# ELU of both graph attentions with the residual inside it: max(y, 0) + x first, the exponential part subtracted last

## What was changed

The sum with x is taken into the first VectorE operation, which now needs y and x and not ScalarE's result: `prT = max(y, 0) + x`. ScalarE's relu(1 - exp(y)) is subtracted last: `x = prT - lk`, on VectorE for attention 0 and for the last group of attention 1, on GpSimd for the other groups of attention 1. The number of operations and their tile sizes stay as they were. Since `lk` is now read by the last operation, ScalarE's next write to it (`attn_act_z`) waits for that one (`x_ready`) instead of for the ELU (`elu_ready`).

```diff
--- before.py
+++ after.py
@@ -255,7 +255,7 @@
 
 def attn_act_z(st, a, g):
     a.wait_ge(st["z_done"], g + 1)
-    need(a, st["elu_ready"], g)
+    need(a, st["x_ready"], g)
     a.activation(st["lk"][:, :], st["bank"][:, :], ACT.Copy).then_inc(st["z_ready"], 1)
 
 
@@ -311,10 +311,20 @@
         .then_inc(st["y_ready"], 1)
 
 
-def attn_dve_elu(st, v, g):
+def attn_dve_positive(st, v, src, const_ready, g):
+
+    settle(v, const_ready)
+    v.wait_ge(st["y_ready"], g + 1)
+    v.scalar_tensor_tensor(st["prT"][:, :], st["y"][:, :], 0.0, src, ALU.max, ALU.add)\
+        .then_inc(st["elu_ready"], 1)
+
+
+def attn_dve_negative(st, v, x, const_ready, g):
+
+    settle(v, const_ready)
+    v.wait_ge(st["elu_ready"], g + 1)
     v.wait_ge(st["yneg_ready"], g + 1)
-    v.scalar_tensor_tensor(st["prT"][:, :], st["lk"][:, :], -1.0, st["y"][:, :], ALU.mult, ALU.max)\
-        .then_inc(st["elu_ready"], 1)
+    v.tensor_tensor(x[:, cols(g)], st["prT"][:, :], st["lk"][:, :], ALU.subtract).then_inc(st["x_ready"], 1)
 
 
 def attn_pool_split(st, p, zero, g):
@@ -329,10 +339,12 @@
     p.tensor_tensor(part_of(st, 2), st["rest"][:, :, :], part_of(st, 1), ALU.subtract).then_inc(st["split_step"], 1)
 
 
-def attn_pool_residual(st, p, x, src, const_ready, g):
+def attn_pool_negative(st, p, x, const_ready, g):
     settle(p, const_ready)
     p.wait_ge(st["elu_ready"], g + 1)
-    p.tensor_tensor(x[:, cols(g)], src, st["prT"][:, :], ALU.add).then_inc(st["x_ready"], 1)
+    settle(p, const_ready)
+    p.wait_ge(st["yneg_ready"], g + 1)
+    p.tensor_tensor(x[:, cols(g)], st["prT"][:, :], st["lk"][:, :], ALU.subtract).then_inc(st["x_ready"], 1)
 
 
 def build(nc, A, out):
@@ -722,7 +734,7 @@
                 if i0 == N:
                     attn_pool_split(at1, p, zero, N - 1)
                 if live("attn1", i0, -1) and not last(i0):
-                    attn_pool_residual(at1, p, x, xe[:, i0 % 2, :], const_ready, i - 2)
+                    attn_pool_negative(at1, p, x, const_ready, i - 2)
                 if live("attn1", i0) and i0 != N:
                     attn_pool_split(at1, p, zero, i - 1)
                 if live("pool", i0):
@@ -1178,14 +1190,18 @@
                         for q in range(2):
                             h = slice(2 * q * P, 2 * (q + 1) * P)
                             xh = slice((N - 1) * GW + 2 * q * P, (N - 1) * GW + 2 * (q + 1) * P)
+                            v.wait_ge(at1["y_ready"], N + q)
+                            v.scalar_tensor_tensor(at1["prT"][:, h], at1["y"][:, h], 0.0, xe[:, i0 % 2, h], ALU.max,
+                                                   ALU.add).then_inc(at1["elu_ready"], 1)
+                        for q in range(2):
+                            h = slice(2 * q * P, 2 * (q + 1) * P)
+                            xh = slice((N - 1) * GW + 2 * q * P, (N - 1) * GW + 2 * (q + 1) * P)
+                            v.wait_ge(at1["elu_ready"], N + q)
                             v.wait_ge(at1["yneg_ready"], N + q)
-                            v.scalar_tensor_tensor(at1["prT"][:, h], at1["lk"][:, h], -1.0, at1["y"][:, h], ALU.mult,
-                                                   ALU.max).then_inc(at1["elu_ready"], 1)
-                            v.wait_ge(at1["elu_ready"], N + q)
-                            v.tensor_tensor(x[:, xh], xe[:, i0 % 2, h], at1["prT"][:, h], ALU.add)\
+                            v.tensor_tensor(x[:, xh], at1["prT"][:, h], at1["lk"][:, h], ALU.subtract)\
                                 .then_inc(at1["x_ready"], 1)
                     else:
-                        attn_dve_elu(at1, v, i - 2)
+                        attn_dve_positive(at1, v, xe[:, i0 % 2, :], const_ready, i - 2)
                 if attn0:
                     attn_dve_max(at0, v, i + 2)
                 if live("norm0", i0) and i0 != -LEAD["route"]:
@@ -1224,11 +1240,8 @@
                     measure(at0["norm"], 2, x_loaded, 16 * 3)
                     make_mask(2, 0)
                 if attn0:
-                    attn_dve_elu(at0, v, i + 2)
-                    settle(v, const_ready)
-                    v.wait_ge(at0["elu_ready"], i + 3)
-                    v.tensor_tensor(x[:, cols(i + 2)], x[:, cols(i + 2)], at0["prT"][:, :], ALU.add)\
-                        .then_inc(at0["x_ready"], 1)
+                    attn_dve_positive(at0, v, x[:, cols(i + 2)], const_ready, i + 2)
+                    attn_dve_negative(at0, v, x, const_ready, i + 2)
                 if run:
                     weigh(n + 4, i, 4)
                 if attn1 and i0 != N:
```

## What the kernel has to compute

```python
def _L0_gnn_ref(h, adj, W, a):          # _L1_gnn_ref is alike
    ...
    alpha = jax.nn.softmax(e, axis=-1)
    out = jnp.einsum('bij,bjd->bid', alpha, Wh)
    return jax.nn.elu(out)
...
x = x + _L0_gnn_ref(_layernorm(x, axis=-1), adj, L0_gnn_W, L0_gnn_a)
x = x + _L0_ffn_ref(_layernorm(x, axis=-1), ...)      # 6 experts, top 2
x = x + _L1_gnn_ref(_layernorm(x, axis=-1), adj, L1_gnn_W, L1_gnn_a)
x = x + _L1_ffn_ref(_layernorm(x, axis=-1), ...)      # 8 experts, top 2
```

## Baseline

| | before |
|---|---|
| median of 3 runs | 606.33 us (606.3 to 608.36) |
| profiled execution, its own time | 609.18 us |
| span of the profiled execution | 607.4 us |
| rounds with all stages live, one round to the next | about 25.6 us (SyncE's store of the routing weights at 245.40 and at 271.05) |
| PE busy over the span | 562.7 us (93%) |
| DVE busy | 452.5 us (74%) |
| ACT busy | 414.8 us (68%) |
| POOL busy | 232.0 us (38%) |
| busy from 200 to 300 us: PE, DVE, ACT, POOL | 96.37, 84.03, 76.49, 38.70 us |
| granted TensorE clock from 200 to 300 us | 1.00 |

### One profiled run, no edit

How to read it: one execution, slowest core, us unless ns; L and a number is a source line. 1 busy time by engine, 2 the same in 40 slices (tenths; PEclk the granted TensorE clock), 3 DMA queues, 4 the chain that set the end, 5 groups by cost and what they waited for, 6 DMA issues and landing times.

```text
span 607.4 us, 15121 instructions
## 1 busy us (share of the span) xinstructions
PE 562.7 (93%) x3858; PEld 463.6 (76%) x3859; DVE 452.5 (74%) x1653; ACT 414.8 (68%) x1101; POOL 232.0 (38%) x449
## 2 busy tenths in 40 slices
PE   7689999999999999999999999999878899999993
PEld 5556677777777677877777777777657799999993
DVE  3767878888788887888879888776555267777677
ACT  1246666877768687776877868867732368878783
POOL 6212214343343423344243342331332026666664
PEclk9889999999999999999999999999998599999998
DMA  8404315144150431505224052132020377777732
GB/s 210 101 19 139 107 52 157 35 125 126 34 156 18 138 103 53 156 1 155 80 76 156 1 155 65 41 106 91 16 71 0 98 229 230 228 224 218 220 117 69
DMA packets 78833, 66.45 MB, mean 109 GB/s; under 512 B 9916, under 2 KB 64460, under 8 KB 78796
## 3 DMA queue, kind: packets, MB, share of 16 engines
q1 hardware_dynamic: 65562, 60.60, 33.2%
q10 hardware_dynamic: 13234, 5.42, 3.3%
HBM read 61.57 MB, written 4.42 MB: 109 GB/s over the span
## 4 chain that ended last, share of the span: by engine, by line
PE 31%; DVE 18%; DMA 16%; issue 12%; ACT 11%; SPq 5%; POOL 4%; ACTq 1%; DVEq 1%; POOLq 0%
DMA x<-in_x 12%; PE bank L1685 5%; SPq L616 4%; PE wide L1685 4%; PE bank L1695 4%; PE wide L1695 4%; DMA w_scratch<-wrow 3%; ACT p_xn L119 3%; PE bank L1455 3%; PE bank L1468 2%; DVE h2w L1050 2%; DVE route_stats L87 2%; ACT h L799 2%; DVE at_prT L316 2%; ACT at_lk L283 1%
## 5 line engine op out<-in xcount | busy, mean ns | idle before, releaser
L1468 PE MATMUL bank<-w,h2w 128*128 128x128 f32 x768 | 104.5, 279 | 1.2 <-DVE h2w L1050 1.1
L1455 PE MATMUL bank<-h,w 128*128 128x512 f32 x192 | 99.0, 597 | 0.4 <-ACT h L804 0.2
L1468 PEld LDWEIGHTS bank<-w,h2w 128*128 128x128 f32 x768 | 94.8, 192 | 5.9 <-DVE h2w L1050 2.6
L799 ACT ACTIVATE h<-bank,b 128x512 f32<-128x512 f32 x96 | 66.3, 690 | 40.4 <-PE bank L1455 38.7
L804 ACT ACTIVATE h<-bank,b 128x512 f32<-128x512 f32 x96 | 66.0, 687 | 13.1 <-PE bank L1449 13.0
L1050 DVE TENSOR_TENSOR h2w<-h,wide_w 128x512 f32<-128x512 f32 x96 | 64.7, 676 | 9.3 <-ACT h L799 9.3
L1447 PE MATMUL bank<-xnTh,w1h 128*128 128x512 f32 x96 | 67.0, 698 | 0.0
L100 POOL TENSOR_TENSOR route_var_eps<-route_mean_var,eps 128x4 f32<-128x4 f32 x16 | 11.0, 688 | 113.1 <-DVE route_mean_var L93 113.0
L100 POOL TENSOR_TENSOR at_var_eps<-at_mean_var,eps 128x4 f32<-128x4 f32 x32 | 12.0, 374 | 95.8 <-DVE at_mean_var L93 95.8
L239 PE MATMUL wide<-at_wh,at_prT 128*128 128x129 f32 x256 | 36.1, 286 | 8.3 <-ACT at_prT L275 8.3
L268 ACT ACTIVATE at_pr<-at_lk,at_nm 128x128 f32<-128x128 f32 x128 | 41.1, 404 | 4.0 <-DVE at_nm L303 4.0
(11 more groups left out here) (263 smaller groups left out, 1399.3 us busy)
## 6 DMA issues: line engine op xcount, KB each, us to landing
wide_w<-w_scratch SPq DMA_DIRECT2D x96, 256.0 KB, 4.4
mask<-in_L_ffn_W SPq DMA_DIRECT2D x124, 128.0 KB, 2.3
x<-in_x SPq DMA_DIRECT2D x16, 256.0 KB, 6.0
adj_in<-in_adj SPq DMA_DIRECT2D x16, 256.0 KB, 6.5
wide_w<-bmix_scratch SPq DMA_DIRECT2D x16, 256.0 KB, 3.4
xin<-in_x SPq DMA_DIRECT2D x15, 256.0 KB, 6.3
out<-at_pr ACTq DMA_DIRECT2D x8, 256.0 KB, 2.9
out<-at_prT ACTq DMA_DIRECT2D x7, 256.0 KB, 2.9
```

What stands on the lines that cost most here:

```text
L799: a.activation(h2[:, e % 2, :], b_h2[:, :], ACT.Relu, bias=b2[:, e:e + 1]).then_inc(h2_ready, 1)
L1455: pe.matmul(b_h2[:, :], w2[:, e, :], h1[:, e % 2, :], start=True, stop=True).then_inc(l2_done, 1)
L1468: last = pe.matmul(b_out[:, s], h2w[:, e % 2, s], w3[:, e, :], start=False, stop=(e == E0 - 1), skip_group_check=True)
```

## A guess before measuring

The prediction took a loop through several engines, no single one, to bound the round. About four fifths of 8.1 us of wait, 6.5 us, off 606.3 gave 599.8 us, with a range from 597.6 to 604.0 us.

## On the chip

The kernel now needs 1.5% less time.

| | before | changed |
|---|---|---|
| median | 606.32 us (4 runs, 604.22 to 608.36) | 597.54 us (4 runs, 596.36 to 598.30) |
| ratio to before | | 0.9854, 95% interval 0.9815 to 0.9892 |
| profiled execution, its own time; its span | 609.18; 607.4 us | 596.36; 594.6 us |
| PE, DVE, ACT busy, 200 to 300 us | 96.37, 84.03, 76.49 us | 98.69, 87.36, 78.79 us |
| stores of routing weights, first and last | 41.77, 418.17 us | 41.77, 409.06 us |

What follows compares the result with a forecast made beforehand.

Steps and rivals of the forecast that it cites:

- a loop through several engines sets the round: Each round: VectorE's sum, routing statistics, store, weight loads, load of x, then VectorE, ScalarE, TensorE; no single engine bounds it.
- attention 1 gives nothing: Attention 1: VectorE didn't wait in the full rounds and operation counts stay the same, so no gain was given to it.
- 0.50 us a round is cut: Attention 0, VectorE: the last operation starts at 266.41 instead of 266.91, 0.50 us off the loop each round.
- a fifth of it is lost on the way: Whole span: about four fifths of 8.1 us, 6.5 us, reach the end; the rest is lost.
- 8.1 us of wait: VectorE's gap waiting for ScalarE in attention 0, 8.1 us over the span in 15 rounds, taken as the base.
- allowance for TensorE's order: Part of the 8.1 us lost where TensorE's order takes over; TensorE was 96.37 of 100 us busy, waiting 0.8 us a round.

## Looking back

### Why the prediction was right in its mechanism and short in its size

**The main cause.** In attention 0, VectorE's first operation behind the reciprocal row sums and the routing weights no longer waits for ScalarE's relu(1 - exp(y)). The path from the start of VectorE's `wgt` to the start of the write of x fell from 1.64 to 0.94 us a round, and the round, over 11 full rounds, from 25.64 to 24.94 us, both by 0.70 us. That the two agree so closely is in part luck: one round of the changed kernel lasted 27.10 us, and with attention 0 alone changed the path came to 0.95 us and the round to 24.72 us, a cut of 0.92 us. With this one wait put back into the changed kernel it took 605.5 us, where the kernel before took 605.8 us on the same chip; with attention 0 alone changed it took 596.9 us.

**That a loop through several engines sets the round, held.** The prediction read it from the waits: VectorE's sum, the routing statistics and weights, their store, the weight loads, the load of x, then VectorE again. Issuing the load of x one group ahead in the kernel before, with ELU and sum as they were, brought 605.8 down to 594.1 us and the round from 25.64 to 24.54 us. That opened the loop at its other end: the same 0.5 us wait for ScalarE was still there in each round, though taking it out of that kernel too brought only 0.17 us a round. The Trainium skill's page "DMA: Bandwidth & Descriptors" advises in its section "Rules for kernel authors" to issue a DMA early, compute, and wait on its semaphore late; this run agrees, by 11.7 us.

The loop's sum can be checked as well. Take a mean full round, subtract the path from `wgt` to the write of x, and subtract the mean time that the loads of x in these rounds took from issue to landing. The kernel before leaves 25.64 - 1.64 - 6.10 = 17.90 us, the changed one 24.94 - 0.94 - 6.03 = 17.97 us, the one with attention 0 alone changed 24.72 - 0.95 - 5.83 = 17.94 us, and the one with the wait put back 25.53 - 1.63 - 5.95 = 17.95 us. The four agree within 0.07 us, so where their rounds differ, these two terms account for it. Why the landing differs from trace to trace is open.

**That attention 1 gives nothing, held.** The prediction put no gain on attention 1. With its operations restored to their old order the kernel took 596.9 us, a gain of 8.9 us, against 8.8 us for the whole change.

**That 0.50 us a round is cut, was too small: it was 0.70 us.** The prediction started the freed operation where the one before it ended (265.32 + 0.29 = 265.61), which made the cut equal to the recorded wait. But an operation of VectorE with nothing to wait for starts before the one ahead of it has ended. In the changed kernel `max(y, 0) + x` starts at 261.94, 0.15 us after the 0.29 us `wgt` at 261.79. In the kernel before the ELU started 266.11 - 265.32 = 0.79 us after `wgt`. This alone makes the cut 0.64 us there. In the mean over the full rounds the first step fell from 0.79 to 0.17 us. The rest is the step from the first operation to the second, which was 0.85 us in the mean before and 0.77 us after. In the kernel before it took 0.80 us in one round and 0.90 us in the next, by turns, the longer with a wait of 0.21 us for the ELU:

```profile
291.60 0.69 DVE L316 SCALAR_TENSOR_TENSOR at_prT<-at_lk,at_y 128x512 f32<-128x512 f32 x1 [0.51 <-ACT at_lk L283]
292.50 0.69 DVE L1230 TENSOR_TENSOR x<-x,at_prT 128x512 f32 x1 [0.21 <-DVE at_prT L316]
```

With the wait for ScalarE put back the second step was 0.78 us and it was the first step that took 0.79 and 0.90 us by turns, so the whole path was 1.63 us again. Where this 0.1 us of every second round comes from is open. The Trainium skill's page "VectorE: DVE Perf Modes" says in its section "The DRAIN you can't avoid" that a next operation that isn't held starts earlier than the flush of the pipe would let it; the trace agrees, as 0.69 us operations follow one another every 0.60 us where the later one doesn't wait for the one ahead. The same section says of eight chained copies, timed with a semaphore after each and with one only after the last, that the semaphore costs nothing extra. Here the step across VectorE's own semaphore is 262.71 - 261.94 = 0.77 us in the changed kernel and 266.91 - 266.11 = 0.80 us before, 0.17 to 0.20 us more than 0.60 us. These measured steps are what the path is made of; how much of them is the wait itself is not shown, since the later operation also reads what the first one wrote, and no run took the wait alone away.

**That a fifth of it is lost on the way, was wrong.** The prediction took 8.1 us of wait, in 15 rounds, and let four fifths reach the end, 6.5 us; that gave 599.8 us and a range that ended at 597.6 us, just above the 597.54 us measured. Its allowance for TensorE's order, and for filling and draining, wasn't needed in that size. The 8.1 us were also not the right base. 1.36 us of them stand in the first filling round, where x is written at 26.11 us before and at 26.10 us in the changed kernel, so nothing was gained there. In the other fourteen rounds the recorded waits come to 6.8 us, but the path from `wgt` to the write of x is shorter by 9.3 us. `wgt` still starts at 61.68 us in both traces, and the last store of routing weights is 9.1 us earlier, so nearly the whole of that cut came through. Eleven rounds of 0.70 us are 7.7 us of that, and the other rounds and the fill give 1.4 us. The interval of the ratio allows gains from 6.5 to 11.2 us, so the size beyond the loop's 7.7 us isn't resolved by the timed runs.

**Where TensorE ends it.** The allowance for TensorE's order had a true ground, which comes later. With the load of x one group ahead in both kernels, TensorE shows 100.00 us busy of 100 and the rounds are 24.54 us with the old order and 24.37 us with the new. The late rounds of the changed kernel, 24.35 to 24.47 us from its store at 266.85 on, already lie there: over four of them TensorE shows 97.67 us busy of 97.67, and VectorE waited for x in only one, for 0.24 us.

```profile
266.85:364.52 97.67, 97.67 (x647) 77.69 (x646) 87.01 (x309) 78.59 (x198) 39.08 (x81) 1.00 0.32 97
```

With x loaded early the same cut in VectorE's chain brings 0.17 us a round in place of 0.70. That TensorE's order of work is this last limit is argued from its busy time and the nearly fixed length of the rounds; it wasn't tested by taking work from TensorE. The ends of matmuls are modelled, and its busy time was 24.82 us a full round in the kernel before and 24.42 us in these late rounds for the same work, so that it is not a pure measure of work.

**What scattered.** One load of x in the changed kernel's profiled execution took 8.1 us to land, where the others of the full rounds took 5.3 to 6.4 us, and that round lasted 27.10 us. VectorE waited for that x (the load, with its KB and us to landing, then the wait):

```profile
x<-in_x SPq DMA_DIRECT2D x1, 256.0 KB, 8.1
```

```profile
152.63 0.29 DVE L87 BATCH_NORM_STATS2 at_stats<-x 128x6 f32 x1 [2.70 <-DMA x<-in_x]
```

With attention 0 alone changed no round was longer than 25.13 us. A round that ends on this load passes the scatter of the load on, and with the early load the full rounds took 24.41 to 24.67 us with the old order and, but for one of 24.01 us, 24.37 to 24.44 us with the new. What delayed this one load is open.

### What to carry to other kernels

In a residual around an activation that is made in parts by two engines, form first what needs only the early part, and let the late part enter in the very last operation; the operation count stays and one drops out of the serial path. Price such a move by start-to-start times on the engine and not by the recorded wait alone: the wait leaves out the overlap of neighbouring operations, here 0.14 us in the round read, beside a recorded wait of 0.51 us. Then follow the loop all the way round: the load of x at its other end was worth 11.7 us alone, more than the change, and the two together 15.9 us, less than their sum, as one would expect where both shorten the same loop and the rounds end near the same length, 24.4 to 24.5 us.

### What the runs showed of the hardware

On VectorE, 128x512 float32 operations of 0.69 us follow each other every 0.60 us when the second doesn't wait for the first. When the second waits for the first by a semaphore and reads its result, they start further apart: the ELU and the sum 0.79 to 0.91 us in the kernel before, the two operations in their place 0.77 to 0.78 us in the changed kernel, and in both kernels the product with the slope and the maximum behind it 0.71 to 0.73 us. A 256 KB load of x issued right behind six weight loads of 256 KB on the same queue took 5.3 to 8.1 us to land in the full rounds of the changed kernel, with the same six loads ahead of it each time.
